# Edge tiles picked by TensorE in a two-layer graph kernel: three per run from bf16 parts in place of two from f32 rows

### What does this kernel compute?

```python
# layer 0
ss, vv = s[src], v[src]                       # rows of x gathered by edge
out0 = C0 * (ss*e0 @ W1 + einsum('eui,ei->eu', vv, e1)*INV3 @ W2)
out1 = C1 * (p3 + p4 + p5)                    # products of ss, vv with e0, e1
m_agg = segment_sum(concat(out0, out1), dst)
x1 = layernorm(x + (x + relu(linear(m_agg))))
# layer 1
w  = relu(edge_attr_10 @ fc1 ...) @ fc2       # weights per edge, from 10 radial values
y  = linear(x1)[src]                          # rows of y gathered by edge
sums = segment_sum(products of w, y, edge_attr_4, dst)
out = layernorm(x1 + (self_interaction(x1) + 0.5*linear(sums)))
```

### Which lines change?

Three tiles in place of two are picked in the last block of a run, so that block has no gather left. The node rows are no longer read in f32: in the first run, which now picks nothing and gathers all its tiles, ScalarE and VectorE split each node row into three bf16 parts whose sum is the row, and ScalarE's queue stores them in DRAM (`x_parts`). The 27 later runs load the parts (960 bytes a row where it was 640), their one-hots are bf16, and each pick is three bf16 matmuls with the same one-hot where it was one f32 matmul. To free PSUM banks, two results of the node step move to other banks, and the second layer's first matmul waits for two more semaphores.

```diff
-PICKED = 2
+PICKED = 3
-        pick_rows = [work[:, shared0 + 480 + 480 * n:shared0 + 960 + 480 * n].rearrange("p (r d) -> p r d", d=D) for n in range(3)]
-        pick_hot = [work[:, prod0 + 768 * n:prod0 + 768 * n + 768].rearrange("p (r e) -> p r e", r=3) for n in range(2)]
+        pick_rows = [work[:, shared0 + 480 + 720 * n:shared0 + 1200 + 720 * n].bitcast(BF16).rearrange("p (r m d) -> p r m d", r=3, m=3) for n in range(3)]
+        pick_hot = [work[:, prod0 + 576 * n:prod0 + 576 * n + 576].bitcast(BF16).rearrange("p (r e) -> p r e", r=3) for n in range(2)]
...
+        x_parts = dram("x_parts", [NPAD, 3, D], BF16)
...
             def sum_rows(self, last):
-                return banks[(2, 3)[self.layer] if last in (None, 0) else 4 + last][:, 0:D]
+                if last in (None, 0):
+                    return banks[3][:, 2 * P:2 * P + D] if self.layer == 0 else banks[3][:, 0:D]
+                return banks[4 + last][:, 0:D]
...
             def lin_rows(self, last):
-                return banks[4 if last in (None, 0) else last - 1][:, 0:2 * D].rearrange("p (l d) -> p l d", l=2)
+                return banks[2 if last in (None, 0) else last - 1][:, 0:2 * D].rearrange("p (l d) -> p l d", l=2)
...
-        RUNS = (ITERS - 1) // RUN
+        RUNS = (ITERS - 1) // RUN - 1
...
+                    for i in range(1, RUN + 1):
+                        for q in range(U):
+                            gather_block(pool, i, q, False, table, loaded, landed, freed)
                     with pool.Fori(0, RUNS) as b:
...
                 def load_group(b, g):
...
-                    act.dma_start(pick_rows[g % 3][:, 0:len(tiles), :], a["x"][tiles[0] * P:(tiles[-1] + 1) * P, :].rearrange("(r p) d -> p r d", p=P))\
+                    act.dma_start(pick_rows[g % 3][:, 0:len(tiles)].rearrange("p r m d -> p r (m d)"),
+                                  x_parts[tiles[0] * P:(tiles[-1] + 1) * P].rearrange("(r p) m d -> p r (m d)", p=P))\
                        .then_inc(pick_loaded[g % 3], 16)
+                def split_load(g):
+                    if g >= 2:
+                        act.wait_ge(split_staged, g - 1)
+                    ...
+                def split_store(g):
+                    act.wait_ge(least_done, g + 1)
+                    ...
+                def split_rows(g):
+                    ...
+                        act.activation(split_x[g % 2][:, 0:n, :], split_in[g % 2][:, 0:n, :], ACT.Copy)
+                        ...
+                        act.activation(split_parts[g % 4][:, 0:n, 0, :], split_in[g % 2][:, 0:n, :], ACT.Copy).then_inc(split_staged, 1)
+                    if g >= 1:
+                        ...
+                        act.wait_ge(rest_done, g)
+                        act.activation(split_parts[(g - 1) % 4][:, 0:n, 1, :], split_rest[:, 0:n, :], ACT.Copy).then_inc(middle_done, 1)
+                    if g >= 2:
+                        split_store(g - 2)
+                    if g == len(GROUPS):
+                        split_store(g - 1)
+                        for m in range(4):
+                            act.wait_ge(split_stored[m], 16 * len(GROUPS[m::4]))
                 def body(i, first, last, tile, pick):
                     for q in blocks(last):
+                        if preparing(i, q) is not None:
+                            split_rows(preparing(i, q))
...
                 def pick_group(b, g):
...
                     for r, t in enumerate(GROUPS[g]):
                         for k in range(PICKED):
-                            mm = pe.matmul(pick_out[:, k, :], pick_hot[g % 2][:, r, k * P:k * P + P], pick_rows[g % 3][:, r, :],
-                                           start=(t == 0), stop=(t == NT - 1))
+                            for m in range(3):
+                                mm = pe.matmul(pick_out[:, k, :], pick_hot[g % 2][:, r, k * P:k * P + P], pick_rows[g % 3][:, r, m, :],
+                                               start=(t == 0 and m == 0), stop=(t == NT - 1 and m == 2))
...
                 pe.wait_ge(fc1_loaded, 6 * 16)
+                pe.wait_ge(nodes0.y_copied, NE + 1)
+                pe.wait_ge(nodes0.pre_done, NE + 1)
                 hidden(0, 0, 1)
...
+                def split_remainders(g):
+                    if g >= 1:
+                        ...
+                        dve.tensor_tensor(parts[:, 0:n, 2, :], split_rest[:, 0:n, :], parts[:, 0:n, 1, :], ALU.subtract).then_inc(least_done, 1)
+                    if g < len(GROUPS):
+                        ...
+                        dve.tensor_tensor(split_rest[:, 0:n, :], split_x[g % 2][:, 0:n, :], split_parts[g % 4][:, 0:n, 0, :], ALU.subtract).then_inc(rest_done, 1)
```

More of the change, by code:

```diff
@@ L90, in build @@
         ROOM = 11248
-        KEPT = 10700
+        KEPT = 10716
         work = sb("work", [P, ROOM])
@@ L122, in build @@
         rad = [carve(BE // 2, 6 * NB).bitcast(BF16) for _ in range(U)]
-        pick_rows = [work[:, shared0 + 480 + 480 * n:shared0 + 960 + 480 * n].rearrange("p (r d) -> p r d", d=D) for n in range(3)]
-        pick_hot = [work[:, prod0 + 768 * n:prod0 + 768 * n + 768].rearrange("p (r e) -> p r e", r=3) for n in range(2)]
-        pick_diag = work[:, prod0 + 1536:prod0 + 1792].rearrange("p (k e) -> p k e", k=PICKED)
+        pick_rows = [work[:, shared0 + 480 + 720 * n:shared0 + 1200 + 720 * n].bitcast(BF16).rearrange("p (r m d) -> p r m d", r=3, m=3) for n in range(3)]
+        pick_hot = [work[:, prod0 + 576 * n:prod0 + 576 * n + 576].bitcast(BF16).rearrange("p (r e) -> p r e", r=3) for n in range(2)]
+        pick_diag = work[:, prod0 + 1152:prod0 + 1536].rearrange("p (k e) -> p k e", k=PICKED)
         pick_src = pick_diag
-        assert PICKED * P == 256 and prod0 + 1792 <= prod0 + 2 * K * ZW and used[0] == shared0 + 480 * 4
+        split_parts = pick_rows + [work[:, prod0:prod0 + 720].bitcast(BF16).rearrange("p (r m d) -> p r m d", r=3, m=3)]
+        split_in = [work[:, prod0 + 720 + 480 * n:prod0 + 1200 + 480 * n].rearrange("p (r d) -> p r d", d=D) for n in range(2)]
+        assert PICKED * P == 384 and prod0 + 1680 <= prod0 + 2 * K * ZW and shared0 + 480 + 2160 <= KEPT
         used[0] = KEPT
@@ L160, in build @@
         iota0 = banks[7][:, 2 * K * W:2 * K * W + W]
-        pick_out = psum_all[:, 5:5 + PICKED, 0:D]
+        pick_out = psum_all[:, 4:4 + PICKED, 0:D]
+        split_x = [banks[4 + n][:, 0:3 * D].rearrange("p (r d) -> p r d", d=D) for n in range(2)]
+        split_rest = banks[6][:, 0:3 * D].rearrange("p (r d) -> p r d", d=D)
         pick_spread = banks[6][:, 0:PICKED * P].rearrange("p (k e) -> p k e", k=PICKED)
@@ L209, in iterations @@
             assert (EARLY - 1) % run == 0
-            body(0, True, False, None, None)
+            for i in range(1 if run == 1 else 1 + RUN):
+                body(i, i == 0, False, None, None)
+            if run > 1:
+                runs -= 1
             with engine.Fori(0, runs) as b:
-                chunks(b, b * run + 1, None)
+                chunks(b, b * run + (EARLY - runs * run), None)
             before_flags()
@@ L242, in groups_at, with preparing @@
             return [] if g is None else [g, g + 1] if g == len(GROUPS) - 2 else [g]
+        def preparing(i, q):
+            return (i - 1) * U + q if isinstance(i, int) and 1 <= i <= RUN else None
         def landed_by(i, s, pick):
@@ L248, in landed_by @@
             if pick is None:
-                return (i + 1) * 16 * K - i // RUN * 16 * PICKED
+                return (i + 1) * 16 * K - max(0, (i - 1) // RUN - 1) * 16 * PICKED
             n, b = pick
-            return b * (16 * (RUN * K - PICKED)) + (16 * K * (n + 2) - 16 * PICKED * (n == RUN - 1))
+            return b * (16 * (RUN * K - PICKED)) + (16 * K * (n + 2 + RUN) - 16 * PICKED * (n == RUN - 1))
         def refill_indices(sp, i, h, loaded, landed, pick):
@@ L704, in build @@
             sem(n) for n in ("pick_idx_loaded", "pick_diag_set", "pick_spread_done", "pick_src_set", "pick_hot_set", "pick_done", "pick_out_set"))
+        split_loaded, split_stored = ([sem(f"{m}{n}") for n in range(4)] for m in ("split_loaded", "split_stored"))
+        split_staged, rest_done, middle_done, least_done = (sem(f"split_{n}") for n in ("staged", "rest_done", "middle_done", "least_done"))
         pick_loaded = [sem(f"pick_loaded{n}") for n in range(3)]
@@ L865, in gather_all @@
                             for q in range(U):
-                                gather_block(pool, b * RUN + (n + 1), q, False, table, loaded, landed, freed,
+                                gather_block(pool, b * RUN + (n + RUN + 1), q, False, table, loaded, landed, freed,
                                              PICKED if table is not y_dram and picking((n, b), q) else 0)
-                    for i in range(RUNS * RUN + 1, ITERS - 1):
+                    for i in range(RUNS * RUN + RUN + 1, ITERS - 1):
                         for q in range(U):
@@ L951, in load_group @@
```

(51 more changed lines are left out.)

### What does the profiler show before the change?

How to read it: one execution, slowest core, us unless ns; L and a number is a source line. 1 busy time by engine, 2 the same in 40 slices (tenths; PEclk the granted TensorE clock), 3 DMA queues, 4 the chain that set the end, 5 groups by cost and what they waited for, 6 DMA issues and landing times.

```text
span 3885.3 us, 121831 instructions
## 1 busy us (share of the span) xinstructions
PE 3593.0 (92%) x41545; PEld 3180.9 (82%) x41545; DVE 2433.5 (63%) x6163; ACT 509.8 (13%) x1191; POOL 2912.2 (75%) x3079
## 2 busy tenths in 40 slices
PE   7888889899999999999799999999999999999998
PEld 6888778888888888888687777777788888888887
DVE  6656556556666666666465566655566666666665
ACT  2000000001111111111111111111122221222122
POOL 7777777777777777777677777777777777777776
PEclk9999999999999999999899999999999999999999
DMA  6555555555555555555333333333333333333333
GB/s 169 141 136 141 136 140 140 140 137 150 151 149 152 147 149 148 153 147 149 86 78 78 79 78 78 79 78 78 79 84 87 85 85 87 85 85 85 86 85 75
DMA packets 508924, 436.28 MB, mean 112 GB/s; under 512 B 163464, under 2 KB 459378, under 8 KB 508626
## 3 DMA queue, kind: packets, MB, share of 16 engines
q0 software_dynamic: 147360, 251.69, 26.6%
q10 hardware_dynamic: 185546, 112.77, 10.6%
q1 hardware_dynamic: 175935, 70.68, 7.7%
HBM read 410.72 MB, written 24.06 MB: 112 GB/s over the span
## 4 chain that ended last, share of the span: by engine, by line
POOL 40%; issue 25%; PE 22%; DMA 7%; SPq 2%; DVE 2%; ACTq 1%; DVEq 1%; POOLq 1%; ACT 1%
POOL work L268 40%; PE psum_all L1075 10%; PE psum_all L323 5%; PE psum_all L327 4%; DMA work<-in_x,idx 3%; PE psum_all L457 2%; DMA work<-y_dram,idx 1%; DMA work<-in_src 1%; SPq L760 1%; DMA idx<-in_src 1%; DVEq L192 1%; DMA work<-in_x 1%; DVE work L282 0%; PE psum_all L476 0%; ACT work L416 0%
## 5 line engine op out<-in xcount | busy, mean ns | idle before, releaser
L268 POOL DMA_INDIRECT work<-y_dram,idx x1563 | 1482.7, 949 | 495.1 <-issue 445.0
L268 POOL DMA_INDIRECT work<-in_x,idx x1507 | 1428.5, 948 | 459.5 <-issue 431.6
L323 PE MATMUL psum_all<-work 128*128 128x128 f32 x6252 | 939.8, 287 | 224.0 <-DVE work L313 98.1
L323 PEld LDWEIGHTS psum_all<-work 128*128 128x128 f32 x6252 | 807.4, 194 | 380.0 <-DVE work L313 167.5
L1075 PE MATMUL psum_all<-work 128*128 128x160 f32 x5488 | 872.6, 309 | 0.2
L1075 PEld LDWEIGHTS psum_all<-work 128*128 128x128 f32 x5488 | 774.3, 192 | 19.7 <-issue 2.9
L309 DVE TENSOR_TENSOR work<-psum_all,work 128x384 f32<-128x384 f32 x521 | 290.7, 558 | 639.0 <-DMA work<-y_dram,idx 635.2
L1148 PE MATMUL psum_all<-fc,work 100*128 100x192 f32 x3126 | 650.5, 345 | 0.0
L1148 PEld LDWEIGHTS psum_all<-fc,work 100*128 100x128 f32 x3126 | 496.2, 190 | 90.9 <-issue 90.9
L1301 DVE TENSOR_TENSOR work<-work,psum_all 128x768 f32<-128x768 f32 (+1 forms) x476 | 437.5, 919 | 164.5 <-PE psum_all L1075 152.3
L1008 ACT ACTIVATE work<-psum_all 100x384 f32<-100x384 f32 x521 | 255.1, 490 | 1322.3 <-PE psum_all L1125 1302.4
(11 more groups left out here) (107 smaller groups left out, 1365.9 us busy)
## 6 DMA issues: line engine op xcount, KB each, us to landing
work<-in_x ACTq DMA_DIRECT2D x448, 240.0 KB
work<-y_dram,idx POOLq DMA_INDIRECT x1563
work<-in_x,idx POOLq DMA_INDIRECT x1507
rad_dram<-work SPq DMA_DIRECT2D x261, 45.0 KB
work<-rad_dram SPq DMA_DIRECT2D x521, 22.5 KB
work<-rad_dram SPq DMA_DIRECT2D x521, 15.0 KB
work<-rad_dram SPq DMA_DIRECT2D x521, 7.5 KB
work<-in_radial SPq DMA_DIRECT2D x87, 90.0 KB
```

The source lines that it names most:

```text
L268: pool.indirect_dma_start(gat[q][:, k, :], None, table, bass.IndirectOffsetOnAxis(idx[h][:, t:t + 1], 0)).then_inc(landed[q], 16)
L323: pe.matmul(bank[0].rearrange("p (j n) -> p j n", j=4), rows[:, k, 0:P], hots[:, k, 1:5, :], start=(k == 0), stop=(k == K - 1))
```

### How long did it take before?

| | |
|---|---|
| time, median of 3 | 3888.38 us |
| time of the profiled execution | 3887.15 us |
| span of its profile | 3885.3 us |
| PE busy | 3593.0 us, 92% |
| PEld (weight loads) busy | 3180.9 us, 82% |
| POOL (GpSimd) busy | 2912.2 us, 75% |
| DVE (VectorE) busy | 2433.5 us, 63% |
| ACT (ScalarE) busy | 509.8 us, 13% |
| chain that ended last | POOL 40%, issue 25%, PE 22%, DMA 7% |
| gathers, first and second layer | 1507 and 1563 |
| mean granted TensorE clock | 0.980 of full speed |

### What was expected?

GpSimd's gathers were taken to bound early runs and TensorE late ones. From 3888.4 us, 12.5 us (early) and 4 us (late) came off and 1 us (splitting) was added: 3873 us, predicted as 3872 us, range 3855 to 3930 us.

### What happened to the run time?

New time over old: 1.0391, so slower.

The kernel with the change takes 4040.20 us (median of 4, 4037.83 to 4042.49) where the kernel before takes 3887.93 us in the same comparison: a ratio of 1.0391, 95% interval 1.0373 to 1.0409, or 152 us more. The forecast was 3872 us, with a range of 3855 to 3930 us.

A forecast was written before the change was run, and what follows sets the result against it.

The forecast's parts named there:

- The failing step of the forecast: First layer, late runs: TensorE takes over as the bound, busy 65.1 us a run against 63.75 us of gathers.
- TensorE's busy time: First layer, per run: 58.2 us early and 61.7 us late, plus 3.4 us for picks, giving 61.6 and 65.1 us.
- The price of a bf16 matmul: TensorE's picks: 72 ns for 160 columns, half of 145 ns, so 49 x 9 instructions take 31.8 us a run.
- The rival of the forecast: TensorE's picks: bf16 instructions every 81 ns, late runs about 69 us, fifteen lose 60 us, about 3935 us; slower 0.30.
- 4 us of gain for tails: Fifteen late runs: almost no gain with TensorE as bound, but 4 us allowed because some busy time is tails.
- The gain in the early runs: Twelve early runs with picks: one gather fewer each, 1.25 us, 15 us in all, less 2.5 us for two put back.
- The gather's price: GpSimd in the first layer: 1.25 us a gather, 240 in 300 us, whatever the stretch.
- VectorE's longer compare: One-hot compare on VectorE: 768 to 1152 columns, about 0.45 us more at each of 17 groups, fitting its idle time.
- Splitting the rows: Splitting node rows in three early rounds, beside the gathers: costs 1 us at most.

### Why was the prediction wrong?

**The main cause: each jump back in TensorE's program now waits for instructions.** In the first layer TensorE goes through one run of three rounds per pass of a loop; an early loop holds the runs before round 40, a late one those from then on, with the work on finished nodes added. The loop body of a run on TensorE grew from 1587 to 2076 instructions in the early loop and from 1695 to 2184 in the late one, because each f32 pick, two matmul and two load instructions, became three bf16 matmuls, each with a weight load, and a third tile was picked: 392 instructions became 882. From then on TensorE stood idle 5.1 to 6.5 us at each jump back, one a run, and the matmuls behind the gap ran at the lower clock (six of them in 1.64 us instead of 0.91 us). The queue that brings instructions moved 40 pieces of 16.4 KB in the 300 us from 1200 us on, where it had moved none. With TensorE's runs written out as straight code, and everything else as in the change, the excess over the kernel before fell from 152 us to 18 us. The failing step of the forecast is the one that took TensorE's busy time as the length of a late run, 65.1 us, and had no term for the supply of TensorE's instructions, that is, it put it at nothing. A late run took 75.1 us. Of the 9.9 us more than the 65.19 us before, 7.3 us are the jump back (75.10 against 67.82 us in straight code: 5.66 us of gap and 1.7 us of lower clock). The early runs, forecast at 63.75 us, took 67.1 us, of which the jump back cost 2.7 us (against 64.4 us in straight code), since the gathers hide the rest. Eleven early and thirteen late jump backs at these prices are 125 us of the 134 us that straight code won back.

**The loop's place counts beside its length.** This was shown with kernels that differ by instructions outside the loops. In the kernel before, 64 semaphore increments between the early and the late loop brought the gap to each jump back of the late one, and 3889.7 us became 3945.2 us, of which the increments themselves took 10 us. In a form of the changed kernel with one bf16 matmul of 480 columns in place of three of 160 (it leaves out the addition of the three parts), the late loop of 1596 instructions had the gap at each jump back, and 96 increments took it away: the excess over the kernel before fell from 102 us to 9 us. So no length alone is the threshold: a loop of 1695 instructions had no gap at one place and the gap at another.

**The price of a bf16 matmul: right.** The forecast put one of 160 columns at 72 ns, half of the 145 ns of an f32 instruction. Twenty-seven of them take 1.91 us from start to start in straight code, 71 ns each. The rival of the forecast, 81 ns a matmul with its own weight load each time, with a late run of about 69 us, didn't happen; the time went far above the rival's 3935 us for another reason.

**TensorE's busy time: right; that it is the whole run: not quite.** In straight code TensorE is busy 290.3 us of 300 in the late stretch, 65.6 us of a run of 67.82 us, against a forecast of 65.1 us. But 2.2 us of idle time a run stay (ScalarE's copy of the picked rows, 0.8 us, VectorE's operands, the copy of the node sums), and the forecast had counted the other way, allowing 4 us of gain for tails. So a late run is 2.6 us longer than before even without the gap (67.82 against 65.19 us), instead of about level; the comparison of the two traces overstates this, as said below.

**The gain in the early runs: half of it.** The gather's price held (240 in 300 us with straight code, 1.25 us each). In straight code an early run fell from 65.0 to 64.4 us, not to the 63.75 us that 51 gathers take; that leaves about 8 us of the 15 us forecast for the twelve early runs, and with the jump back they lose 2 us each. Why 0.6 us a run stays above the gathers wasn't tested.

**VectorE's longer compare: right in size.** 1152 columns take 1348 ns where 768 took 950 ns in late rows, 0.40 us more against a forecast of 0.45 us, and it fits VectorE's idle time: it is busy 219 of 300 us, and TensorE waited for VectorE's operands 3.5 us in the late 300 us of straight code, against 8.0 us before.

**Splitting the rows: right in size.** The first run with picks starts 3.4 us later in straight code than the same run before (104.3 against 100.9 us). Two more gathers are 2.5 us of that, and 0.9 us are left for the splitting, where the forecast allowed 1 us.

Without the jump back the change would still have been slower, by 18 us (1.0038, interval 1.0024 to 1.0052), and not faster by 16 us as forecast. Between the trace of straight code and that of the kernel before, the first run with picks starts 3.4 us later, the twelve early runs win 7.8 us, and the late ones up to the last lose 35.8 us, 31 us in all. But the kernel before took 3887.93 us where its trace was taken and 3898.88 us in the comparison of the straight code. So 11 of the 31 us aren't the change's, and about 20 us are left for the 18 us that were measured. In which runs the 11 us fall no trace shows; the 2.6 us of a late run are an upper figure.

A sign was in the trace of the kernel before. Two of its early runs ended in an idle TensorE of 6.0 and 5.6 us with "issue" as the releaser and the half-speed matmuls behind it, and 20 pieces of program, as the instruction queue brings them, fall in the stretch from 300 to 900 us that holds both. Nothing in the forecast priced them.

The Trainium skill (Runtime: NRT & Kernel Launch, Instruction fetch mechanics) says that TensorE keeps 128 KiB of program, 2048 instructions, refilled in blocks of 256, and that a taken branch whose target isn't held stalls until the block is fetched. By that rule a body of 2076 instructions reloads at each jump back, and the trace agrees: 5.1 to 6.5 us of gap. But 2048 instructions aren't the bound here, as a loop of 1596 and, moved, one of 1695 had the gap at each jump back too. The same section of the Trainium skill gives the window as two pages. Here TensorE jumped back over 1695 instructions without a gap and with nothing on the instruction queue for 300 us, so for TensorE the measurement decides for more than two. The section also says that a long kernel needn't fit, as the sequencer streams it, and the straight program, with 36 pieces fetched in 300 us and no gap, agrees.

### What carries over to other kernels?

Before a change adds instructions to a loop of an engine, count the loop body in the compiled program, and look in the trace at the end of a pass. An idle engine with no releaser, traffic on the instruction queue in every pass and a clock that has dropped came together in every kernel here that had the gap. Three cheap matmuls for one dear matmul can take no more TensorE time and still lose, since here they are six instructions instead of four, and with a third tile 882 instead of 392. A single instruction with more columns, straight code on that engine alone, or a few idle instructions that move the loop are ways out to be timed; the idle instructions aren't free (96 increments took 15 us once). Where an engine is busy for 95% of a run that another engine paces, add its remaining waits to its busy time before calling it the new length of the run.

### What did the runs show of the hardware that wasn't expected?

- A loop on TensorE of 1695 instructions went back without a gap, one of 1596 didn't, and moving each by 64 or 96 instructions swapped them: 55 us lost in one kernel (3889.7 to 3945.2 us), 93 us won in another (102 us over the kernel before, then 9 us). If the program is kept in pieces of 256 instructions, at most 7 of them without a gap, all loops timed here fit but one: 1488 instructions, which had no gap, touch 7 pieces at most, 1596 or 1695 touch 7 or 8 by where they start, and over 2000 touch 9 or more. This is an inference; where a program lies against the pieces isn't in a trace. The early loop of the kernel before doesn't fit it, with a gap at 2 of its 12 jump backs, and at 6 of 12 in the kernel in which only the late loop was moved; why stays open.
- Fetching the program showed no idle time while it ran straight on: 36 pieces in 300 us with straight code and no gap, 40 pieces in the same time with a gap of 5.3 to 5.7 us at each jump back.
- Every gap of a jump back, from 4.3 to 6.7 us, was followed by matmuls at the lower clock, six in 1.64 us instead of 0.91 us, which added 1.7 us to a gap of 5.7 us.
- Semaphore increments that nothing waits for took about 0.16 us each on TensorE: 96 of them added 14.9 us of idle time between the two loops, 64 of them 10.1 us.
